# A transformer block on one core: side work of the next image moved to other slots, and slot 0's second layer in f16 halves

## The diff under test

Slot 0 of images 1 to 3 is no longer whole: its second layer runs in f16 halves like any other, and only slot 24 of images 0 to 2 stays in f32. Image 1's affinity exponentials leave slot 0: the first half runs ahead of the loop, before the load of gelu's table, and the second is made from tanh, as exp(z) = (1 + tanh(z/2)) / (1 - tanh(z/2)). The scaled affinities move from GpSimd to VectorE, the normalised ones from VectorE to GpSimd. The table of side pieces is reordered, with a table of its own for image 2 (whose next-but-one image does not exist), normalisations of token groups 5 and 6 come earlier, and eight filler matmuls (`keep_busy(8)`) ahead of the loop go.

```diff
-NORMAL = {0: 2, 4: 3, 9: 4, 11: 5, 18: 6}
+NORMAL = {0: 2, 4: 3, 9: 4, 10: 5, 12: 6}
...
-    return (i % SLOTS == SLOTS - 1 and i < ALL - SLOTS) or (i % SLOTS == 0 and i > 0)
+    return i % SLOTS == SLOTS - 1 and i < ALL - SLOTS
...
-                                ((1, "LOG", 1), SIDE, 0, 2), ((0, "TRN", 0), 3, 0, 1)]}
+                                ((0, "TRN", 0), 3, 0, 1), ((1, "LOG", 1), SIDE, 0, 2)]}
...
+        EARLY = {(1, 1): (0, "TRN", 1), (3, 0): (0, "TRN", 2),
+                 (3, 1): (1, "SFT", 0, 0, 4), (4, 0): (1, "SFT", 0, 1, 4), (4, 1): (1, "SFT", 0, 2, 4),
+                 (5, 0): (1, "SFT", 0, 3, 4), (5, 1): (1, "SUPT", 0), (6, 0): (1, "QKV", 0), (6, 1): (1, "SCO", 0),
+                 (7, 0): (0, "TRN", 3), (8, 0): (1, "PRT", 0), (8, 1): (1, "HEA", 0), (9, 0): (1, "HET", 0),
+                 (9, 1): (1, "PRO", 0), (10, 0): (1, "PRO", 1), (10, 1): (1, "AFT", 0), (11, 0): (1, "AFT", 1),
+                 (11, 1): (1, "PIX", 0), (12, 0): (0, "TRN", 4), (12, 1): (1, "PIX", 1), (20, 1): (0, "TRN", 6),
+                 (22, 1): (1, "TRN", 0)}
+        TABLE = {**EARLY, (13, 0): (2, "SF", 0), (13, 1): (1, "PIX", 2), (14, 0): (1, "AFT", 2), (14, 1): (1, "PIX", 3),
+                 (15, 0): (2, "SF", 1), (15, 1): (1, "PIX", 4), (16, 0): (1, "AFT", 3), (16, 1): (1, "PIX", 5),
+                 (17, 0): (0, "TRN", 5), (17, 1): (1, "PIX", 6), (18, 0): (2, "SF", 2), (18, 1): (2, "SF", 3),
+                 (19, 0): (2, "CEN", 0), (19, 1): (2, "LOG", 0), (20, 0): (2, "LOG", 1), (21, 0): (2, "LOG", 2),
+                 (21, 1): (2, "LOG", 3)}
+
+        SHORT = {**EARLY, (13, 0): (1, "AFT", 2), (13, 1): (1, "PIX", 2), (14, 0): (1, "PIX", 3), (14, 1): (1, "AFT", 3),
+                 (15, 0): (1, "PIX", 4), (15, 1): (1, "PIX", 5), (16, 0): (1, "PIX", 6), (16, 1): (0, "TRN", 5)}
+
+        def pixels_over(b):
+
+            return 17 if b + 2 < B else 16
...
-            def affinities_scaled(b):
-                pool.wait_ge(S["exp_ready"], 2 * b + 2)
+            def affinity_weights(b):
                 pool.wait_ge(S["scale_ready"], 2 * b + 2)
-                scale_affinities(pool, 0, PAIRS, ps1.link).then_inc(S["affr_ready"], 2)
+                pool.wait_ge(S["aff_hi"], 2 * b)
+                pool.wait_ge(S["aff_lo"], b)
+                pool.tensor_tensor(affn[:], aff[:, 0:T, :], affs[:, 1, 0:T].unsqueeze(2).to_broadcast([PT, T, K9]),
+                                   ALU.mult).then_inc(S["aff_ready"], 2)
...
-                        if slot == 2:
-                            affinities_scaled(b + 1)
-                        if slot == 5:
+                        if slot == 3:
+                            affinity_weights(b + 1)
+                        if slot == 6:
                             affinities_low(b + 1)
-                        if slot == 18:
+                        if slot == pixels_over(b) + 1:
                             pixel_deviation(b + 1)
...
+            def affinity_tanh():
+                t0, t1 = half_tiles(1)
+                act.wait_ge(S["shifted"], 4)
+                act.activation(aff[:, t0:t1, :], aff[:, t0:t1, :], ACT.Tanh, scale=0.5).then_inc(S["aff_tanh"], 1)
+                act.wait_ge(S["aff_tanh"], 1)
+                act.activation(affd[:], aff[:, t0:t1, :], ACT.Copy, bias=1.0, scale=-1.0).then_inc(S["aff_tanh"], 1)
...
+            tokens_turned(0, 0)
+            affinity_exponentials(1, 0)
             act.activation(scrap[:, 5:6], scrap[:, 0:1], ACT.Gelu)
-            tokens_turned(0, 0)
...
                     if i == 0:
-                        affinity_exponentials(1, 0)
-                        affinity_exponentials(1, 1)
-                    if slot == 3:
+                        affinity_tanh()
+                    if slot == 5:
                         affinities_high(b + 1)
-                    if slot == 7:
+                    if slot == 6:
                         attention_tanh(b + 1)
...
+            def affinity_quotient():
+                t0, t1 = half_tiles(1)
+                dve.wait_ge(S["aff_tanh"], 2)
+                n1.link(dve.reciprocal(affd[:], affd[:]))
+                dve.scalar_tensor_tensor(out=aff[:, t0:t1, :], in0=aff[:, t0:t1, :], scalar=1.0, in1=affd[:], op0=ALU.add,
+                                         op1=ALU.mult).then_inc(S["exp_ready"], 1)
...
+            def affinities_scaled(b):
+                dve.wait_ge(S["scale_ready"], 2 * b + 2)
+                dve.wait_ge(S["side_done"], number[(b - 1, "SFT", 0)] + 1)
+                scale_affinities(dve, 0, PAIRS).then_inc(S["affr_ready"], 2)
...
+            logits(1, 0)
+            affinity_shift(0)
             normalise(0, 1)
-            logits(1, 0)
             gate_ranks(0)
             gate_sums(0)
             gate_weights(0)
-            affinity_shift(0)
...
-                if b + 1 < B and slot == 22:
-                    gate_ranks(b + 1)
...
+                    if i == 2:
+                        affinity_quotient()
                     if slot in (1, 2):
                         affinity_sums(b + 1, slot - 1)
-                    if slot == 3:
-                        affinity_weights(b + 1, 0)
-                        affinity_weights(b + 1, 1)
-                    if slot == 8:
+                    if slot == 2:
+                        affinities_scaled(b + 1)
+                    if slot == 7:
                         attention_weights(b + 1)
-                    if 12 <= slot <= 17:
-                        pixel_statistics(b + 1, slot - 12)
-                    if slot == 17:
-                        pixel_statistics(b + 1, 6)
+                    for v in (first, second):
+                        if v and v[1] == "PIX":
+                            pixel_statistics(b + 1, v[2])
...
+                    if slot == 23:
+                        gate_ranks(b + 1)
...
-                    if slot in (4, 5, 6, 7):
-                        statistics(b + 2, {4: 0, 5: 5, 6: 12, 7: 18}[slot], {4: 5, 5: 12, 6: 18, 7: T}[slot])
+                    if slot in (3, 4, 5, 6, 8):
+                        statistics(b + 2, *{3: (0, 8), 4: (8, 12), 5: (12, 17), 6: (17, 20), 8: (20, T)}[slot])
...
-                if v == (0, "TRN", 0):
-                    keep_busy(8)
```

More of the change, by code:

```diff
@@ L188, in build @@
         affn = sb("affn", [PT, T, K9])
+        affd = sb("affd", [PT, T - HALF_T[1], K9])
         affs = sb("affs", [PT, 3, PAIRS * TR])
@@ L221, in super_weight, with scale_affinities @@
             return affr[:, t * NP:(t + 1) * NP]
-        def scale_affinities(engine, k0, k1, between=None):
+        def scale_affinities(engine, k0, k1):
             wide = affr[:].rearrange("p (k q) -> p k q", k=PAIRS)[:, :, 0:TR * NP].rearrange("p k (j n) -> p k j n", j=TR)
@@ L233, in scale_affinities @@
                                                [p1 - p0, last - k0, j1 - j0, K9]), ALU.mult)
-                if between and p0 == 0:
-                    between(ins)
             return ins
@@ L248, in build @@
             ones_in zeros_set pool_set ident16_set gatew_done gatew_set w_hi weights_set
-            cell_ready stats_done pixels_done shifted exp_ready scale_ready aff_ready affr_ready
+            cell_ready stats_done pixels_done shifted exp_ready scale_ready aff_ready affr_ready aff_tanh
             aff_hi aff_lo prob_tanh prob_ready so_hi so_mid norm_ready xs_ready xhi_ready xlo_ready
@@ L293, in side_at @@
+        SHORT = {**EARLY, (13, 0): (1, "AFT", 2), (13, 1): (1, "PIX", 2), (14, 0): (1, "PIX", 3), (14, 1): (1, "AFT", 3),
+                 (15, 0): (1, "PIX", 4), (15, 1): (1, "PIX", 5), (16, 0): (1, "PIX", 6), (16, 1): (0, "TRN", 5)}
+        def pixels_over(b):
+            return 17 if b + 2 < B else 16
         def side_at(b, slot, half):
-            entry = TABLE.get((slot, half))
+            entry = (TABLE if b + 2 < B else SHORT).get((slot, half))
             if entry is None or b + entry[0] >= B:
@@ L791, in affinities_scaled_first, with first_weights @@
                 scale_affinities(dve, 2 * k, 2 * k + 2).then_inc(S["affr_ready"], 1)
-            def affinity_weights(b, k):
+            def affinities_scaled(b):
+                dve.wait_ge(S["scale_ready"], 2 * b + 2)
+                dve.wait_ge(S["side_done"], number[(b - 1, "SFT", 0)] + 1)
+                scale_affinities(dve, 0, PAIRS).then_inc(S["affr_ready"], 2)
+            def first_weights(k):
                 t0, t1 = half_tiles(k)
[L795 to L798, removed]
+                dve.wait_ge(S["scale_ready"], k + 1)
                 dve.tensor_tensor(affn[:, t0:t1, :], aff[:, t0:t1, :], per_token(affs[:, 1, t0:t1], K9), ALU.mult
@@ L1015, in _ @@
             affinity_shift(1)
-            affinity_weights(0, 0)
+            first_weights(0)
             affinity_sums(0, 1)
             affinities_scaled_first(1)
-            affinity_weights(0, 1)
+            first_weights(1)
             split_weights((0, 1))
```

## The program it belongs to

```python
x = x + _L0_conv_ref(_ln_c(x), xl, qkv_w, proj_w, proj_b)
#   aff = softmax(pix . sf9 * scale)           pixel-to-cell affinities, 9 cells around
#   sft = fold(pix . aff) / fold(aff.sum)      49 super tokens
#   out = proj(attention(qkv(sft)))            8 heads over the super tokens
#   pix_out = unfold(out) . aff                back to pixels
t = _to_tokens(x)
t = t + _L0_ffn_ref(_ln_t(t), gate_w, gate_b, w1, b1, w2, b2)
#   probs = softmax(t @ gate_w + gate_b); the top 2 of 4 kept and normalised
#   h = gelu(t @ w1[e] + b1[e]);  y = h @ w2[e] + b2[e];  sum of masked[e] * y
```

## Where the time went without the edit

| | us |
|---|---|
| time before, median of 3 runs | 578.9 (577.29 to 582.36) |
| profiled execution, its own time | 574.71 |
| profiled execution, span of the trace | 572.8 |
| TensorE matmul busy | 519.6 (91%) |
| VectorE busy | 413.9 (72%) |
| ScalarE busy | 367.2 (64%) |
| GpSimd busy | 107.1 (19%) |

### Its profile

The page is one execution under the profiler, slowest core; times in us unless marked ns, Lnnn a source line. Parts: engine busy times, 40 slices in busy tenths (PEclk is TensorE's granted clock), DMA queues, the critical chain, the costliest instruction groups (busy, mean ns, idle before and its releaser), DMA issues.

```text
span 572.8 us, 14453 instructions
## 1 busy us (share of the span) xinstructions
PE 519.6 (91%) x6014; PEld 385.6 (67%) x6014; DVE 413.9 (72%) x1079; ACT 367.2 (64%) x365; POOL 107.1 (19%) x198
## 2 busy tenths in 40 slices
PE   8899997889898989898988989898988599998995
PEld 5886865766766767676666667675656387675655
DVE  7474957786876678787767687867787557878665
ACT  1053269658766567667766567757877557887873
POOL 2310012333101500415100600310101500111010
PEclk9668589999999999999999999999999789999999
DMA  8760020000000003000000000000000000000000
GB/s 251 230 175 2 2 66 20 15 17 1 16 15 2 15 16 87 15 10 7 15 1 15 16 7 11 17 1 15 15 17 2 15 15 3 16 15 16 15 15 17
DMA packets 15718, 17.51 MB, mean 31 GB/s; under 512 B 13781, under 2 KB 13917, under 8 KB 15262
## 3 DMA queue, kind: packets, MB, share of 16 engines
q1 hardware_dynamic: 14626, 14.86, 9.2%
q10 hardware_dynamic: 1028, 1.74, 1.1%
HBM read 11.78 MB, written 4.82 MB: 29 GB/s over the span
## 4 chain that ended last, share of the span: by engine, by line
PE 60%; ACT 14%; issue 8%; DVE 7%; POOL 7%; DMA 3%; SPq 0%; POOLq 0%; ACTq 0%; DVEq 0%
PE ps L1274 24%; PE ps L1303 10%; ACT h L653 7%; PE ps L1308 5%; PE ps L1139 4%; ACT hh L661 3%; PE ps L1126 3%; PE ps L1295 3%; DMA xt<-xtok 3%; PE ps L1106 2%; PE ps L1290 2%; POOL affr L231 2%; DVE xt L983 2%; ACT xhl L615 2%; POOL x L450 1%
## 5 line engine op out<-in xcount | busy, mean ns | idle before, releaser
L967 DVE TENSOR_TENSOR hl<-h,hh 128x1536 f16<-128x1536 f32 x94 | 169.6, 1805 | 31.5 <-issue 25.3
L1274 PE MATMUL ps<-xhl,w_hi 97*128 97x512 f16 (+1 forms) x672 | 177.9, 356 | 14.6 <-ACT xhl L615 14.6
L653 ACT ACTIVATE h<-ps 128x1536 f32<-128x1536 f32 (+1 forms) x100 | 142.4, 1424 | 64.8 <-PE ps L1274 64.4
L983 DVE SCALAR_TENSOR_TENSOR xt<-ps,gl,xt 128x96 f32<-128x96 f32 (+1 forms) x400 | 99.9, 309 | 67.5 <-PE ps L1308 58.6
L661 ACT CAST hh<-h 128x1536 f16<-128x1536 f32 x94 | 137.7, 1465 | 3.0
L1274 PE MATMUL ps<-xhl,w_lo 97*128 97x512 f16 (+1 forms) x336 | 114.9, 355 | 0.0
L1303 PE MATMUL ps<-w_lo,hh 128*128 128x96 f16 x1128 | 108.1, 207 | 0.0
L1303 PE MATMUL ps<-w_hi,hh 128*128 128x96 f16 x1128 | 108.1, 207 | 0.0
L450 POOL TENSOR_TENSOR x<-xs,x 128x384 f16<-128x384 f32 (+1 forms) x28 | 37.5, 1338 | 361.5 <-ACT x L608 361.5
L1303 PEld LDWEIGHTS ps<-w_lo,hh 128*128 128x128 f16 x1128 | 97.7, 98 | 6.3 <-issue 0.2
L1303 PEld LDWEIGHTS ps<-w_hi,hh 128*128 128x128 f16 x1128 | 99.0, 98 | 3.3
(11 more groups left out here) (160 smaller groups left out, 517.0 us busy)
## 6 DMA issues: line engine op xcount, KB each, us to landing
xch<-x SPq DMA_DIRECT2D x4, 1176.0 KB, 7.4
out<-xt SPq DMA_DIRECT2D x24, 192.0 KB, 2.1
xt<-xtok SPq DMA_DIRECT2D x4, 663.0 KB, 12.6
xt<-xtok SPq DMA_DIRECT2D x4, 612.0 KB, 10.9
h<-w ACTq DMA_DIRECT2D x2, 576.0 KB
wqkv_sb<-wqkv ACTq DMA_DIRECT2D x1, 228.0 KB
tab<-table ACTq DMA_DIRECT2D x1, 117.0 KB, 4.2
out<-xt SPq DMA_DIRECT2D x4, 24.0 KB, 1.8
```

What stands on the lines that cost most here:

```text
L653: act.activation(h32[:, i % 3, :, 0:width(i)], z, ACT.Gelu, scale=1.0 / WS).then_inc(S["h_ready"], 1)
L967: dve.tensor_tensor(hl[:, i % 2, :, 0:n], h32[:, i % 3, :, 0:n], hh[:, i % 3, :, 0:n], ALU.subtract).then_inc(S["hl_ready"], 1)
L983: ins = dve.scalar_tensor_tensor(out=xt[0:n, b, t, 0:C], in0=ps[0:n, Y, j * C:(j + 1) * C], scalar=gl[0:n, b % 2, t, e:e + 1], in1=xt[0:n, ...
L1274: ins = pe.matmul(ps[:, CH * (i % 2) + c, k * m:(k + 1) * m], ww[:, w0:w0 + 128], xhl[:, b % 2, half, r * UT:r * UT + m], start=(n == 0), ...
```

## A guess before measuring

TensorE was taken to bound the loop over slots, stopping where chains on other engines end late. The terms 7 + 3.4 + 2.5 + 2 - 1 = 14 us gave 565 us from 578.9, range 558 to 574.

## On the chip

The edit saved 5.3% of the run time.

The changed kernel takes 549.19 us (median of 4 runs, 546.81 to 550.13) beside 579.24 us for the kernel before: a ratio of 0.947, 95% interval 0.942 to 0.952. That is 30 us, twice the 14 us of the forecast.

The account below looks back on a forecast made before the run.

Parts of the forecast that it names:

- The stop at the end of image 2: End of image 2: nearly all of TensorE's 5.4 us idle goes, with about 2 us of low clock, 7 us.
- Three slots in halves instead of f32: Second layer in slot 0 of images 1 to 3: 1.12 us less on TensorE in each, 3.4 us.
- Two table loads fewer in slot 0: Slot 0: two loads of 1.28 us leave the chain that ended last; with the earlier first layer, about 2.5 us.
- the strongest way to a slower kernel: Clock rises late at slot 0 without fillers; VectorE's work stalls TensorE in slots 0 to 3: 587 us; slower 0.06.
- Scaled affinities on VectorE: Half of TensorE's 4.5 us wait for GpSimd's scaled affinities goes, 2 us, less 1 for VectorE's fuller slot 2.

## Review

### Why the prediction was wrong

The forecast was 565 us, within 558 to 574; the time was 549.2 us. The direction was right and the size half of what came. The sum put the largest term at nothing; of the terms in it the first came in full, the second in part, and the others not at all.

- **The main cause was left out: two places in the table of side pieces.** The tokens of units 4 and 5 used to be turned (transposed) on TensorE immediately ahead of the first layer that reads them, so TensorE stood until ScalarE had copied them, in 8 slots (9 waits for that copy in the trace, 14.6 us; 8 of them here). With only these two pieces moved earlier, and three others shifted to make room, the kernel before went to 0.966 of its time (0.960 to 0.973); with these two put back, the changed kernel went from 549.2 to 564.5 us. In the profiles, without the part ahead of the loop, it is 13.2 us one way and 13.6 us the other, half of the 26 us that the span fell. The forecast priced the affinity waits of 4.5 us and left out the largest total in the same list of waits; the diff moved exactly the piece behind it.
- **The stop at the end of image 2, 7 us: size right, and one of its two reasons.** The forecast let the stop go because a shorter table for image 2 ends image 3's pixels a slot earlier, and because image 3's deviation on GpSimd no longer queues behind token group 6. Those slots gained 7.6 us, but without the short table the changed kernel took 546.1 us, no more than with it, and the slots the same 8.23 us. What ended the stop is the normalisation of token group 6 in slot 12 instead of 18: the next image's deviation overwrites scales that this group still needs, so it could not start before slot 18. That edit alone brought the kernel before from 580.1 to 568.8 us, and these slots to 8.23 us. The order in GpSimd's queue does not do it alone: with group 6 normalised in slot 18 again, but the deviation ahead of it in the queue, the changed kernel lost 6.5 us in image 2. The edit also shortened the ends of images 0 and 1 by 1.7 us each, which the sum did not have; in the changed kernel they are 3.1 and 2.9 us shorter, and where the rest comes from is open.
- **Three slots in halves instead of f32, 3.4 us: there in part.** With slot 0 in f32 again the changed kernel took 548.0 us beside 549.2, so the whole times show nothing; in the profiles the first six slots of images 1 to 3 are together 1.4 us longer with f32 than in the changed kernel, and up to 2.6 us longer than in other profiles of the same code. TensorE's block is 1.1 us shorter in each image, but in image 1 TensorE then waits 0.72 us for VectorE, whose subtraction, normalisation and sum follow each other without a gap there. In image 3, where that other work is missing, 0.8 us of the 1.1 came. The forecast counted a saving on TensorE in slots whose end VectorE sets in part, and said of VectorE's share only that it should mostly hide.
- **Two table loads fewer in slot 0, 2.5 us: not there.** With the loads back and the tanh taken out the changed kernel took 547.1 us beside 549.2, so it lost nothing. The loads, 1.28 us each, were exchanged for a reciprocal of 2.01 us on VectorE at a place where VectorE is busy for 7.78 of 8 us. The Trainium skill's "ScalarE: Activation LUTs", in "What ACT_TABLE_LOAD costs", gives 1283 ns for a load, and the trace agrees. TensorE waited 3.56 us behind the reciprocal and what follows it, and its granted clock was 0.81 and 0.76 in the two windows of 8 us around that wait and behind it; the first six slots of image 0 became 3.3 us longer, and 1.6 us in two other profiles with the same code. This is a part of what the forecast gave as the strongest way to a slower kernel, in one image and not in each. The other part, that the clock rises late without the eight filler matmuls, did not come: slot 0 started at 83.22 us for 82.96, and the clock was 1.00 in both from 86 to 94 us. No run puts the fillers back.
- **Scaled affinities on VectorE, 2 us less 1: not there in total.** The wait of 4.5 us for GpSimd became one of 5.6 us for VectorE. It fell from 1.5 to 0.90 and 0.75 us in images 1 and 2, but rose to 3.56 in image 0, behind the reciprocal. With the work back on GpSimd, but the matmuls at their new place, the wait was 11.1 us and the kernel took 553.9 us, so the exchange mostly paid for the earlier place.

With the moves of the first two points alone, two pieces and one normalisation, the kernel before took 552.9 us beside 580.1: 27 of the 30 us by the whole times, and 20.3 of 26.2 us in the loop by the profiles.

### What to carry to other kernels

When a diff reorders a schedule, take the whole list of the bottleneck engine's waits, largest first, and ask of each whether the diff moves its producer or its consumer; the largest one here went with two entries of a table. A step that prepares an operand on the bottleneck engine itself (here a transpose that another engine copies out) belongs at least one other piece of work ahead of its consumer; here that was worth 13 us. Before a shorter block is counted as gain, see in its slot which engine's work runs without a gap: what the block saves can be lost in waiting for that engine, as a part of the 3.4 us was here.

### What the runs showed of the hardware

When a subtraction on VectorE meets one on GpSimd, one of the two takes longer, and not always the same one. Three instructions of the changed kernel in image 0:

```profile
84.17 1.76 DVE L992 TENSOR_TENSOR hl<-h,hh 128x1536 f16<-128x1536 f32 x1
...
87.58 0.91 POOL L459 TENSOR_TENSOR x<-xs,x 128x384 f16<-128x384 f32 x1 [4.14 <-ACT x L624]
87.71 2.40 DVE L992 TENSOR_TENSOR hl<-h,hh 128x1536 f16<-128x1536 f32 x1
```

VectorE's subtraction takes 1.76 us alone and 2.40 us beside GpSimd's. In the run without the short table the same two meet in image 1 as follows, and GpSimd's takes 2.65 us instead of 0.91:

```profile
215.52 2.65 POOL L459 TENSOR_TENSOR x<-xs,x 128x384 f16<-128x384 f32 x1 [16.87 <-ACT x L624]
215.64 1.76 DVE L992 TENSOR_TENSOR hl<-h,hh 128x1536 f16<-128x1536 f32 x1
```

In both GpSimd's starts 0.12 or 0.13 us ahead, so the traces do not show what decides. Of 35 such subtractions of the changed kernel that overlap with an instruction on GpSimd, 7 take 2.0 us or more. The Trainium skill's "GPSIMD Engine Reference", in its "Specifications", says that the two engines share their interfaces to SBUF and contend when a VectorE instruction has two SBUF inputs, as this one has; the traces agree in the times, and do not show the interface. It matters for small effects: slot 1 of image 1 takes 4.16 us where GpSimd's subtraction went first there (the changed kernel) and 3.65 us where VectorE's did.

From slot 4 of image 0 on, profiles of kernels with the same table agree to a few hundredths of a microsecond in nearly every slot; the first three slots of an image can differ by 0.6 us, and the first four of image 0 by 1.6 us. The start of slot 0 came between 81.2 and 86.5 us, and between 81.2 and 85.3 us among the four profiles of kernels that are like the one before up to there. Much of the scatter of the total times may lie there, so effects of 1 or 2 us were read slot by slot from the profiles, and not from the totals.
